# Projections of a graph network as chains, stages started by groups of five blocks

## Chip, cores and metric

The kernel runs on one core of one Trainium2 chip. The metric is device time in microseconds (us), the median of several runs. Below, TensorE is PE in the profile (its weight loads PEld), VectorE is DVE, ScalarE is ACT, GpSimd is POOL and SyncE is SP.

## Reference

Four graph layers follow one another on x of 3125 nodes x 64 features and 50,000 edges, each with its residual and a layer normalization:

```python
x = _layernorm(x + gnn0(x, src, dst, edge_weight, ...))   # 3 TAG layers, 2 hops each
x = _layernorm(x + gnn1(edge_index, x, edge_type_8, ...)) # 2 relational layers
x = _layernorm(x + gnn2(x, edge_index, ...))              # 2 hypergraph layers
x = _layernorm(x + gnn3(x, edge_attr, src, dst, ...))     # 2 message-passing layers

def _rgcn_layer(x, edge_index, edge_type, W, root, bias):
    h = einsum('nd,rdf->rnf', x, W)
    return segment_sum(h[edge_type, src], dst) + x @ root + bias
def _hypergraph_conv(x, node_idx, edge_idx, D_inv, B_inv, W, b):
    e = B_inv[:, None] * segment_sum((x @ W)[node_idx], edge_idx)
    return D_inv[:, None] * segment_sum(e[edge_idx], node_idx) + b
def _mpnn_layer(h, efeat, src, dst, W_msg, b_msg, W_app, b_app):
    m = relu(concatenate([h[src], efeat]) @ W_msg + b_msg)
    agg = segment_sum(m, dst)
    return relu(concatenate([h, agg]) @ W_app + b_app) + h
```

Everything is float32.

## The kernel before, in words

The nodes are held as NB = 25 blocks of 128, so a feature array is a tile of 128 partitions x 25 x 64. After a preparation (sorting of the edges, a weighted adjacency matrix) the work is a sequence of 14 passes, each a sum over edges or over rows of a matrix, with a seam between two passes:

- passes 0 to 5, dense, for the TAG layers: TensorE multiplies the 3200 x 3200 adjacency matrix as it streams in (L797, L821). This ends at 1968 us.
- passes 6 and 7, relational: GpSimd gathers one row of a table in DRAM for each edge by indirect DMA (L663, 416 gathers of 128 rows, into a ring of four groups of eight); TensorE adds them by 0/1 selection matrices that VectorE makes (L902, L1589). Beside this, TensorE counts edges for the hypergraph layers in PSUM banks 4 to 7 (L922, L924), ScalarE drains the counts (L1187 to L1191) and SyncE stores them.
- passes 8 to 11, hypergraph: TensorE multiplies with the stored count matrices, 25 rows each of 14 products (L873). The rows come as uint16 and are converted: in pass 8 by ScalarE alone (L1253), in the others half by ScalarE (L1256), half by VectorE (`second_halves`, L1794). At the end the transposed sums are turned back (L885).
- passes 12 and 13, message passing: gathers as in pass 6, plus the edge attributes, which SyncE loads (L593), TensorE turns and projects (L936, L946) and VectorE adds (L1607), with a ReLU on ScalarE (L1234).

Each seam does this: VectorE reads the sums from PSUM, adds biases and residual x, applies ReLU or `layernorm` (L1644 to L1654: nine steps over 128x1600 or 128x25), and signals `proj_in`. Then a projection runs in NG = 5 groups of GB = 5 blocks. TensorE turns five blocks by the identity into PSUM (`transpose`), ScalarE copies them to `xT` (`turn_out`, L1216), TensorE multiplies by the weights, VectorE drains the product (`drain_products`, or one of its relatives) and signals `product_out`. `project` (L991) does this strictly in turn with one slot of `xT` and one place in PSUM:

```python
for g in range(NG):
    # turn five blocks into bank 5; wait turned_sb (ScalarE's copy)
    # wait product_out of the last group; five products into bank 0 and 1
```

`project_relational` (rgcn1, L1018) turns group g + 1 before it multiplies group g. `project_beside_counts` (rgcn2, L1051) doesn't; VectorE copies its turned blocks itself (L1685, L1686), since banks 4 to 7 hold counts. The projections and their seams, in order: rgcn1 after pass 5, rgcn2 after 6, hyper1 after 7, hyper2 after 9, mpnn1 after 11, app1 and then mpnn2 after 12, app2 and the output after 13. Before passes 6 and 7 GpSimd stores the table in five parts (L652) and waits for them; before 12 and 13 SyncE stores it in one DMA (L588), for which GpSimd waits. In the end SyncE stores x (L597, L598).

The order of the work on each engine is that of the program text: every engine has one instruction stream, and all dependences are semaphore waits written by hand.

Of the kernel before, what the change touches and what calls it, by code (L numbers as in the profile page):

```python
# [14 lines left out]
P = 128  # L15
NODES = 3125
EDGES = 50000
F = 64
# [91 lines left out]
for _i, _p in enumerate(PROJ.values()):  # L110
    _p["index"] = _i
    _p["tr0"] = _tr
    _tr += NG * len(_p["k"])

# [20 lines left out]
def gnn_kernel(nc, a, out):  # L135
    ctx = ExitStack()
    with ctx:
# [291 lines left out]
        std_made = sem("std_made")  # L429
        out_stored = sem("out_stored")  # L430
# [50 lines left out]
        def _(sp):  # L481
# [84 lines left out]
            for g, n in enumerate(GATHERS):  # L566
# [29 lines left out]
            sp.wait_ge(table_made, len(GATHERS) + 1)  # L596
            sp.dma_start(out[0:FULLB * P, :].rearrange("(b p) f -> p b f", p=P), x[:, 0:FULLB, :]).then_inc(out_stored, 16)  # L597
            sp.dma_start(out[FULLB * P:NODES, :], x[0:LASTN, FULLB, :]).then_inc(out_stored, 16)  # L598
            sp.wait_ge(out_stored, 32)
# [3 lines left out]
        def _(pool):  # L603
# [42 lines left out]
            for g, n in enumerate(GATHERS):  # L646
# [8 lines left out]
                else:  # L655
                    pool.wait_ge(table_stored, 16 * (g - 1))
# [13 lines left out]
        def _(pe):  # L670
# [320 lines left out]
            def project(name, inputs, weights):  # L991
                q = PROJ[name]
                d = q["d"]
                pitch = 256 if d == 3 * F else d
                for g in range(NG):
                    m = q["index"] * NG + g
                    for k, (of, kd) in enumerate(zip(inputs, q["k"])):
                        t = q["tr0"] + g * len(q["k"]) + k
                        if g == 0 and k == 0:
                            pe.wait_ge(proj_in, q["index"] + 1)  # L1000
                        if t:
                            pe.wait_ge(turned_sb, t)
                        for b in range(GB):
                            last = nc.tensor.transpose(ps[0:kd, TR0 + b * P:TR0 + (b + 1) * P],
                                                       of[:, g * GB + b, 0:kd], ident[:, :])
                        last.then_inc(turned, 1)
                    pe.wait_ge(turned_sb, q["tr0"] + (g + 1) * len(q["k"]))
                    if m:
                        pe.wait_ge(product_out, m)
                    for b in range(GB):  # L1010
                        c0 = b * pitch
                        for k, (wk, kd) in enumerate(zip(weights, q["k"])):
                            last = nc.tensor.matmul(ps[:, c0:c0 + d], xT[0:kd, k, b * P:(b + 1) * P], wk,  # L1013
                                                    start=k == 0, stop=k + 1 == len(weights),
                                                    skip_group_check=True)
                    last.then_inc(product, 1)

            def project_relational(of):  # L1018
# [3 lines left out]
                def turn(g):  # L1022
                    t = q["tr0"] + g
                    if t:
                        pe.wait_ge(turned_sb, t)
# [5 lines left out]
                pe.wait_ge(proj_in, q["index"] + 1)  # L1031
# [19 lines left out]
            def project_beside_counts(of):  # L1051

                q = PROJ["rgcn2"]
                pe.wait_ge(proj_in, q["index"] + 1)
                for g in range(NG):
                    t = q["tr0"] + g
                    pe.wait_ge(turned_sb, t)
                    pe.wait_ge(product_out, q["index"] * NG + g)
# [4 lines left out]
                    pe.wait_ge(turned_sb, t + 1)  # L1063
                    for b in range(GB):
                        u = g * GB + b
# [47 lines left out]
        def _(act):  # L1113
# [87 lines left out]
            def turn_out(name):  # L1201
                q = PROJ[name]
                for g in range(NG):
                    for k, kd in enumerate(q["k"]):
# [4 lines left out]
                        if q["d2"]:  # L1209

                            to = g % 2
                            if m > 1:
                                act.wait_ge(product, m - min(g, 1))
# [679 lines left out]
```

## Time and profile before

| what | value |
|---|---|
| median of 3 runs | 4856.44 us (4855.47 to 4856.53) |
| profiled execution, its time | 4854.06 us |
| profiled execution, span | 4852.2 us |
| busy: PE, DVE, ACT, POOL | 77%, 30%, 23%, 50% |
| granted TensorE clock, mean | 0.669 |
| seam rgcn1, 1968.0 to 2047.6 | 79.6 us |
| seam rgcn2, 2589.3 to 2665.0 | 75.7 us |
| seam hyper1, 3246.8 to 3286.0 | 39.2 us |
| seam hyper2, 3447.0 to 3487.0 | 40.0 us |
| seam mpnn1, 3639.0 to 3690.0 | 51.0 us |
| seam app1 and mpnn2, 4222.0 to 4276.0 | 54.0 us |
| seam app2 and output, 4808.0 to 4852.2 | 44.2 us |

The profile shows one execution; its times count from the span's start. The granted clock is the share of the full 2.4 GHz that TensorE got: 0.50 is 1.2 GHz. In a timeline, idle before an instruction is given in brackets with what ended it.

### The profile page before, as it was taken

What the parts mean: (1) busy time and instruction counts of PE and PEld (TensorE: products, weight loads), DVE (VectorE), ACT (ScalarE), POOL (GpSimd) and SP (SyncE); (2) the same over time, 40 slices, a digit from 0 to 9 for tenths busy, and PEclk for the clock granted to TensorE, in tenths of its full rate; (3) what the DMA queues carried; (4) which work ended last, traced back from release to release, by engine and by line L of the source; (5) the groups of instructions that cost most, each with busy time, mean ns of one, the idle gap of its engine ahead of it and who ended that gap; (6) DMA issues with size and microseconds to landing.
All of it is one profiled execution on the core that took longest, in us unless ns stands there. A gap on an engine that the chain in (4) does not pass through costs nothing.

```text
span 4852.2 us, 72971 instructions
## 1 busy us (share of the span) xinstructions
PE 3712.5 (77%) x19714; PEld 2940.2 (61%) x19715; DVE 1438.6 (30%) x4770; ACT 1110.2 (23%) x2169; POOL 2438.3 (50%) x2482
## 2 busy tenths in 40 slices
PE   5500088899999899777777557879997999889996
PEld 4500066688496599555554445654556888778885
DVE  8500088740000100444442433431233222122222
ACT  3200036500000000013452663007441111111111
POOL 0777788777000000177771756740004777557774
PEclk8555589999999899655555555558895555555555
DMA  3300025559878888312233332136562222222222
GB/s 139 72 2 2 2 84 196 171 181 295 278 243 266 317 288 284 116 40 61 70 81 84 91 83 61 26 54 224 194 226 44 52 52 52 32 53 52 52 52 30
DMA packets 439576, 570.54 MB, mean 118 GB/s; under 512 B 262443, under 2 KB 286652, under 8 KB 433820
## 3 DMA queue, kind: packets, MB, share of 16 engines
q1 hardware_dynamic: 358588, 472.40, 30.9%
q0 software_dynamic: 79712, 82.19, 9.2%
q10 hardware_dynamic: 1152, 14.48, 0.7%
q8 instruction: 55, 0.90, 0.1%
q14 instruction: 69, 0.57, 0.0%
HBM read 440.99 MB, written 127.84 MB: 117 GB/s over the span
## 4 chain that ended last, share of the span: by engine, by line
PE 37%; POOL 36%; issue 13%; ACT 5%; DMA 4%; DVE 4%; ACTq 1%; POOLq 0%; SPq 0%; DVEq 0%
POOL arena L663 29%; PE ps L797 11%; POOL records_p L621 8%; PE ps L873 6%; PE ps L759 6%; PE ps L821 5%; DMA arena<-adj 2%; PE ps L1013 2%; ACT arena L1187 1%; PE ps L922 1%; ACT ps L1191 1%; PE ps L1067 1%; PE ps L1040 1%; DVE arena L1354 1%; DMA arena<-table,arena 1%
## 5 line engine op out<-in xcount | busy, mean ns | idle before, releaser
L663 POOL DMA_INDIRECT arena<-table,arena x1664 | 1580.2, 950 | 1082.5 <-DMA table<-arena 532.1
L902 PE MATMUL ps<-arena 128*128 128x64 f32 x3328 | 790.2, 426 | 234.3 <-ACT arena L1234 111.5
L902 PEld LDWEIGHTS ps<-arena 128*128 128x128 f32 x3328 | 733.1, 329 | 317.9 <-issue 306.1
L759 PE MATMUL ps<-arena 128*128 128x256 f32 x1456 | 343.4, 393 | 465.7 <-DVE arena L1543 417.8
L759 PEld LDWEIGHTS ps<-arena 128*128 128x128 f32 x1456 | 279.4, 196 | 530.7 <-issue 493.1
L797 PE MATMUL ps<-arena 128*128 x5000 | 573.0, 278 | 22.2 <-DMA arena<-adj 22.1
L797 PEld LDWEIGHTS ps<-arena 128*128 128x128 f32 x5000 | 569.6, 194 | 26.5 <-DMA arena<-adj 16.0
L642 POOL DMA_INDIRECT records_d<-arena,slot_d x391 | 464.3, 1187 | 121.2 <-issue 118.0
L621 POOL DMA_INDIRECT records_p<-arena,slot_p x391 | 379.5, 971 | 233.2 <-issue 123.1
L652 POOL DMA_DIRECT2D table<-arena x10 | 5.5, 551 | 919.6 <-DVE arena L1673 832.7
L922 PE MATMUL ps<-arena 128*128 128x256 bf16 x728 | 285.3, 392 | 182.3 <-ACT ps L1191 106.3
L946 PE MATMUL ps<-arena 64*128 64x64 f32 x1664 | 382.0, 421 | 2.2 <-ACT arena L1226 2.2
L1578 DVE TENSOR_SCALAR arena<-iota_b,arena 128x128 bf16<-128x128 bf16 x728 | 193.7, 267 | 602.7 <-PE ps L924 602.6
L946 PEld LDWEIGHTS ps<-arena 64*128 64x128 f32 x1664 | 362.5, 327 | 15.1 <-ACT arena L1226 3.1
L1589 DVE TENSOR_SCALAR arena<-iota_f,arena 128x128 f32<-128x128 f32 x1664 | 350.5, 301 | 0.0
L1607 DVE TENSOR_TENSOR arena<-ps,arena 128x512 f32<-128x512 f32 x104 | 71.9, 691 | 827.4 <-DMA arena<-table,arena 827.4
L924 PE MATMUL ps<-arena 128*128 128x128 bf16 x1456 | 305.9, 313 | 0.0
L1187 ACT ACTIVATE arena<-ps 128x256 uint16<-128x256 f32 x325 | 124.8, 384 | 762.1 <-PE ps L924 749.9
L873 PE MATMUL ps<-arena 128*64 128x512 f32 (+1 forms) x1400 | 287.9, 559 | 1.0 <-DVE arena L1794 0.2
L821 PE MATMUL ps<-arena 128*64 128x512 f32 (+7 forms) x1000 | 276.3, 436 | 4.3 <-DMA arena<-adj 4.0
L922 PEld LDWEIGHTS ps<-arena 128*128 128x128 bf16 x728 | 75.8, 104 | 335.9 <-issue 335.9
L1234 ACT ACTIVATE arena<-arena 128x512 f32<-128x512 f32 x104 | 65.5, 630 | 892.1 <-DVE arena L1607 892.1
(273 smaller groups left out, 3703.9 us busy)
## 6 DMA issues: line engine op xcount, KB each, us to landing
arena<-adj SPq DMA_DIRECT2D x750, 320.0 KB, 3.5
adj<-arena SPq DMA_DIRECT2D x25, 1600.0 KB
arena<-cnt_s SPq DMA_DIRECT2D x50, 800.0 KB, 4.4
arena<-cnt_d SPq DMA_DIRECT2D x50, 800.0 KB, 4.4
arena<-table,arena POOLq DMA_INDIRECT x1664
arena<-records_d SPq DMA_DIRECT2D x104, 256.0 KB, 3.1
records_d<-arena SPq DMA_DIRECT2D x16, 884.0 KB, 13.1
arena<-records_d ACTq DMA_DIRECT2D x8, 1768.0 KB, 9.8
```

The lines of the kernel that those rows point to most:

```text
L621: nc.gpsimd.indirect_dma_start(out=records_p, out_offset=bass.IndirectOffsetOnAxis(ap=slot_p[0:n, r:r + 1], axis=0), in_=recs[0:n, r, :], ...
L642: nc.gpsimd.indirect_dma_start(out=records_d, out_offset=bass.IndirectOffsetOnAxis(ap=slot_d[0:m, Q0[k] + j:Q0[k] + j + 1], axis=0), in_=r ...
L663: nc.gpsimd.indirect_dma_start(out=msg_ring[:, s, j * F:(j + 1) * F], out_offset=None, in_=tables[n], in_offset=bass.IndirectOffsetOnAxis( ...
L759: last = nc.tensor.matmul(ps[:, bass.ds(cols[j], SB)], to_f[s][:, j, :], from_f[s][:, j, :], start=False, stop=False, skip_group_check=True)
L797: last = nc.tensor.matmul(ps[:, c:c + P], adj_ring[:, j, k * P:(k + 1) * P], of[:, bass.ds(b, 1), :].rearrange("p a d -> p (a d)"), start= ...
L821: last = nc.tensor.matmul(ps[0:d, c0:c1], of[:, b, c:c + d], adj_ring[:, j, c0 - j * CHB * P:c1 - j * CHB * P], start=False, stop=False, s ...
L873: last = nc.tensor.matmul(ps[h * F:(h + 1) * F, q * BANK:q * BANK + c1 - c0], agg[:, b, 0:F], f_ring[:, r % FR, c0:c1], start=False, stop= ...
L902: last = nc.tensor.matmul(ps[:, bass.ds(c, d)], sel_ring[:, s, j, :], rhs, start=False, stop=False, skip_group_check=True)
L922: nc.tensor.matmul(ps[:, bass.ds(c, SB)], to, of, start=False, stop=False, skip_group_check=True)
L924: last = nc.tensor.matmul(ps[:, bass.ds(c + (SB + o * P), P)], of[:, o * P:(o + 1) * P], to, start=False, stop=False, skip_group_check=True)
L946: last = nc.tensor.matmul(ps[:, m0 + j * F:m0 + (j + 1) * F], attrT[:, j * P:(j + 1) * P], w_msge[l][:, :], start=True, stop=True, skip_gr ...
L1589: last = v.tensor_scalar(sel_ring[:, s, j, :], iota_f[:, 0:P], loc_dst[:, bass.ds(c0 + j, 1)], None, ALU.is_equal)
```

## The change

Four things are done. Projections other than the relational ones become chains: `project` turns the blocks of step k + 1 before it multiplies step k, with two slots of `xT` and turns and products in alternating pairs of banks; app1 and mpnn2 are one chain of ten steps. rgcn2 turns the next group between its second and third product. The operations that feed a projection (last product of the normalization, ReLU, copy of the sums) are split into five, each of which signals. After the sums of passes 12 and 13 the second turning waits for all five copies. Residuals (and the second hypergraph bias) are added to another term during a pass, ahead of VectorE's work for it. Tables of passes 12 and 13 and the output leave in five parts. `keep_busy` is defined and not called. The diff, cut to its core:

```diff
+CHAINED = {"hyper1": (4, 0), "hyper2": (0, 0), "mpnn1": (4, 0), "app1": (4, 0), "mpnn2": (4, NG), "app2": (4, 0)}
+READY = {name: k * NG for k, name in enumerate(n for n in PROJ if n != "mpnn2")}
+def turns_at(name, g):
+    base, pos = CHAINED[name]
+    return (base + 4 * ((pos + g) % 2)) % 8 * BANK
+def products_at(name, g):
+    return turns_at(name, g) + 2 * BANK
...
 # SyncE
-                    sp.wait_ge(table_made, g + 1)
-                    sp.dma_start(tables[n].rearrange("(p b) d -> p (b d)", p=P), t64.rearrange("p b d -> p (b d)"))\
-                        .then_inc(table_stored, 16)
+                    for k in range(NG):
+                        sp.wait_ge(product_out, PROJ["mpnn1" if g == 2 else "mpnn2"]["index"] * NG + k + 1)
+                        sp.dma_start(rows_out[:, k * GB:(k + 1) * GB, :], t64[:, k * GB:(k + 1) * GB, :])\
+                            .then_inc(table_stored, 16)
...
+            for k in range(NG):
+                sp.wait_ge(out_made, k + 1)
+                b0, b1 = k * GB, min((k + 1) * GB, FULLB)
+                sp.dma_start(out[b0 * P:b1 * P, :].rearrange("(b p) f -> p b f", p=P), x[:, b0:b1, :]).then_inc(out_stored, 16)
...
 # TensorE, project
+                def turn(k):
+                    name, of, _, g = steps[k]
+                    if name == "mpnn2":
+                        pe.wait_ge(product_out, m0 + g + 1)
+                    else:
+                        pe.wait_ge(proj_in, READY[name] + (NG if after_sums and g else g + 1))
+                    if k >= 2:
+                        pe.wait_ge(turned_sb, m0 + k - 1)
...
+                turn(0)
+                for k, (name, _, w, g) in enumerate(steps):
+                    if k + 1 < len(steps):
+                        turn(k + 1)
+                    pe.wait_ge(turned_sb, m0 + k + 1)
+                    if k >= 2:
+                        pe.wait_ge(product_out, m0 + k - 1)
...
 # TensorE, project_beside_counts
+                turn(0)
+                for g in range(NG):
+                    pe.wait_ge(turned_sb, m0 + g + 1)
                     for b in range(GB):
+                        if b == 2 and g + 1 < NG:
+                            turn(g + 1)
...
 # VectorE
-                step(v.tensor_tensor(x[:, :, :], z, wide_of(rstd[:, :]), ALU.mult))
+                for b in groups():
+                    v.tensor_tensor(x[:, b, :], z[:, b, :], rstd[:, b].unsqueeze(2).to_broadcast([P, GB, F]), ALU.mult)\
+                        .then_inc(done, 1)
...
             step(v.tensor_tensor(part[:, :, 0:F], part[:, :, 0:F], b_tag3[:, :].unsqueeze(1).to_broadcast([P, NB, F]), ALU.add))
+            step(v.tensor_tensor(part[:, :, 0:F], part[:, :, 0:F], x[:, :, :], ALU.add))
...
-            step(v.tensor_scalar(h64[:, :, :], h64[:, :, :], 0.0, None, ALU.max))
-            signal(proj_in)
+            for b in groups():
+                v.tensor_scalar(h64[:, b, :], h64[:, b, :], 0.0, None, ALU.max).then_inc(proj_in, 1)
             drain_beside_counts()
             signal(table_made)
+            dve.wait_ge(product_out, 2 * NG)
+            step(v.tensor_tensor(r64[:, :, :], r64[:, :, :], x[:, :, :], ALU.add))
             run_pass(7)
             v.tensor_tensor(h64[:, :, :], sums(7), r64[:, :, :], ALU.add).then_inc(acc_saved, 1)
             dve.wait_ge(acc_saved, 8)
-            step(v.tensor_tensor(h64[:, :, :], h64[:, :, :], x[:, :, :], ALU.add))
...
+                else:
+                    dve.wait_ge(proj_in, READY["hyper1"] + NG)
+                    step(v.tensor_tensor(x[:, :, :], x[:, :, :], b_hyp[1][:, :].unsqueeze(1).to_broadcast([P, NB, F]), ALU.add))
                 second_halves(2 * k + 1)
...
+            def sums_out(n, name):
+                for b in groups():
+                    v.tensor_copy(agg[:, b, 0:F], sums(n)[:, b, :]).then_inc(proj_in, 1)
+                dve.wait_ge(proj_in, READY[name] + NG)
+                signal(acc_saved)
...
             drain_products("mpnn2", message(1))
-            signal(table_made)
+            dve.wait_ge(product_out, NG * 7)
+            step(v.tensor_tensor(h64[:, :, :], h64[:, :, :], x[:, :, :], ALU.add))
             run_pass(13)
```

## Rows read from the trace of the kernel before

**Rows 1.** stretches: length, busy us (count) of PE, PEld, DVE, ACT, POOL, clock, DMA

```profile
1968.00:2047.60 79.60, 62.97 (x135) 31.94 (x132) 36.62 (x60) 5.80 (x10) 2.80 (x6) 0.53 0.20 83
2047.60:2589.30 541.70, 410.17 (x1924) 298.59 (x1922) 218.56 (x1126) 213.56 (x650) 397.09 (x416) 0.50 0.30 63
2665.00:3246.80 581.80, 410.24 (x1925) 298.65 (x1923) 219.45 (x1127) 211.72 (x644) 396.75 (x416) 0.50 0.28 58
```

**Rows 2.** GpSimd by line: busy, mean ns, idle before and what ended it

```profile
L663 POOL DMA_INDIRECT arena<-table,arena x1664 | 1580.2, 950 | 1082.5 <-DMA table<-arena 532.1 <-issue 501.6 <-PE ps L902 48.9
```

**Rows 3.** VectorE by line, the same columns

```profile
L1699 DVE COPY arena<-ps 128x320 f32<-128x320 f32 x10 | 4.9, 492 | 41.3 <-PE ps L1013 41.3
L1654 DVE TENSOR_TENSOR arena<-arena 128x1600 f32<-128x1600 f32 x4 | 7.3, 1825 | 0.1
L1758 DVE TENSOR_TENSOR arena<-arena 128x1600 f32<-128x1600 f32 x1 | 1.8, 1825 | 0.0
L1768 DVE TENSOR_SCALAR arena<-arena 128x1600 f32<-128x1600 f32 x1 | 1.0, 994 | 0.0
```

**Rows 4.** timeline (start, us, what, idle before): hyper1, then mpnn2

```profile
3261.01 1.28 PE L1004 MATMUL ps<-ident,arena 128*64 128x128 f32 x5 [14.18 <-DVEq L1657]
3263.07 2.50 PE L1013 MATMUL ps<-arena 64*128 64x128 f32 x10 [0.78 <-ACT arena L1216]
3265.50 1.27 PE L1004 MATMUL ps<-ident,arena 128*64 128x128 f32 x5
3283.53 0.49 DVE L1699 COPY arena<-ps 128x320 f32<-128x320 f32 x1 [3.99 <-PE ps L1013]
...
4248.08 1.28 PE L1004 MATMUL ps<-ident,arena 128*64 128x128 f32 x5 [1.13 <-DVEq L1657]
```

**Rows 5.** timeline of TensorE in the projection rgcn1

```profile
2008.67 1.27 PE L1027 MATMUL ps<-ident,arena 128*64 128x128 f32 x5
2009.88 8.90 PE L1040 MATMUL ps<-arena 64*128 64x512 f32 x10
2020.79 1.27 PE L1027 MATMUL ps<-ident,arena 128*64 128x128 f32 x5
```

**Rows 6.** timeline of TensorE in the projection rgcn2

```profile
2592.49 1.28 PE L1061 MATMUL ps<-ident,arena 128*64 128x128 f32 x5 [3.03 <-DVEq L1657]
2594.79 8.89 PE L1067 MATMUL ps<-arena 64*128 64x512 f32 x10 [1.03 <-DVEq L1687]
2606.39 1.25 PE L1061 MATMUL ps<-ident,arena 128*64 128x128 f32 x5 [0.67 <-DVE arena L1694]
2658.98 2.23 PE L1071 MATMUL ps<-arena 64*128 64x64 f32 x10
```

**Rows 7.** start of pass 11: VectorE's first halves, TensorE's first products

```profile
3566.86 2.70 DVE L1794 CAST arena<-arena 128x1536 f32<-128x1536 uint16 x3
3568.69 6.80 PE L873 MATMUL ps<-arena 128*64 128x512 f32 x29
```

**Rows 8.** DMA issues with KB each and median us to landing

```profile
cnt_d<-arena SPq DMA_DIRECT2D x25, 160.0 KB, 1.9
table<-arena SPq DMA_DIRECT2D x2, 800.0 KB, 3.9
```

**Rows 9.** timeline at the starts of passes 7 and 13: first sums, first addition

```profile
2677.03 1.97 PE L902 MATMUL ps<-arena 128*128 128x64 f32 x8 [9.84 <-DMA arena<-table,arena]
4286.98 0.69 DVE L1607 TENSOR_TENSOR arena<-ps,arena 128x512 f32<-128x512 f32 x1 [10.80 <-DMA arena<-table,arena]
```

**Rows 10.** timeline: turning back at the ends of passes 9 and 10

```profile
3448.47 8.90 PE L885 MATMUL ps<-ident,arena 128*128 128x64 f32 x50 [1.10 <-ACT arena L1258]
3559.09 5.79 PE L885 MATMUL ps<-ident,arena 128*128 128x64 f32 x50 [1.10 <-ACT arena L1258]
```

**Rows 11.** busy time in four us of rgcn1

```profile
1992.00:1996.00 4.00, 4.00 (x12) 2.44 (x11) 1.38 (x2) 0.00 (x0) 0.42 (x1) 0.50 0.01 4
```

**Rows 12.** the page's groups: the products of the four hypergraph passes

```profile
L873 PE MATMUL ps<-arena 128*64 128x512 f32 (+1 forms) x1400 | 287.9, 559 | 1.0 <-DVE arena L1794 0.2
```

More of the change, by code:

```diff
@@ L989, in run_pass @@
                 close_pass()
[L991 to L1009, printed above, removed]
-                    for b in range(GB):
[L1011 to L1015, printed above, removed]
@@ L1023, in turn @@
                     t = q["tr0"] + g
+                    pe.wait_ge(proj_in, READY["rgcn1"] + g + 1)
                     if t:
@@ L1053, in project_beside_counts, with turn @@
                 q = PROJ["rgcn2"]
[L1054 to L1058, printed above, removed]
+                m0 = q["index"] * NG
+                def turn(g):
+                    pe.wait_ge(proj_in, READY["rgcn2"] + g + 1)
+                    pe.wait_ge(product_out, m0 + max(g - 1, 0))
                     for b in range(GB):
@@ L1093, in _ @@
             run_pass(7)
-            project("hyper1", [x], [w_hyp[0][:, :]])
+            project([("hyper1", x, w_hyp[0][:, :])])
             pe.wait_ge(product_out, NG * 3)
@@ L1097, in _ @@
             hyper_pass(9)
-            project("hyper2", [h64], [w_hyp[1][:, :]])
+            project([("hyper2", h64, w_hyp[1][:, :])])
             pe.wait_ge(product_out, NG * 4)
@@ L1101, in _ @@
             hyper_pass(11)
-            project("mpnn1", [x], [flat(w_node[0])])
+            project([("mpnn1", x, flat(w_node[0]))])
             pe.wait_ge(product_out, NG * 5)
             run_pass(12)
-            project("app1", [agg], [w_appa[0][:, :]])
-            project("mpnn2", [h64], [flat(w_node[1])])
+            project([("app1", agg, w_appa[0][:, :]), ("mpnn2", h64, flat(w_node[1]))], after_sums=True)
             pe.wait_ge(product_out, NG * 7)
             run_pass(13)
-            project("app2", [agg], [w_appa[1][:, :]])
+            project([("app2", agg, w_appa[1][:, :])], after_sums=True)
         @block.scalar
@@ L1642, in wide_of, with groups, layernorm @@
                 return t.unsqueeze(2).to_broadcast([P, NB, n])
-            def layernorm(z, n):
+            def groups():
+                return [slice(g * GB, (g + 1) * GB) for g in range(NG)]
+            def layernorm(z, n, done):
                 step(v.tensor_reduce(mean[:, :], z, AX.X, ALU.add))
@@ L1757, in _ @@
             dve.wait_ge(acc_saved, 6)
[L1758 to L1760 removed]
+            layernorm(h64, 1, proj_in)
             drain_relational()
@@ L1774, in _ @@
             dve.wait_ge(acc_saved, 8)
-            step(v.tensor_tensor(h64[:, :, :], h64[:, :, :], x[:, :, :], ALU.add))
-            layernorm(h64[:, :, :], 2)
-            signal(proj_in)
+            layernorm(h64, 2, proj_in)
             wait_counts(dve)
```

90 lines of the change are left out of this document (45 added, 45 removed).

## The prediction

> **What bounds the kernel now.** I read first where each engine is busy by stretch, then what GpSimd waited for, then the timeline of the seven seams between passes, then the list of DMA issues. The result in one sentence: the passes keep their length, and the change works on the seams alone.
>
> Pass 6 runs from 2047.6 to 2589.3 us. TensorE is busy for 410 of its 542 us and GpSimd for 397, at a granted clock of 0.50 [rows 1]. GpSimd is what paces it: a gather takes 950 ns and 0.30 us pass before the next one (501.6 us over 1664 of them) [rows 2], so 416 gathers take about 520 us, in passes 6, 12 and 13 alike. Pass 7 has them too, and in it GpSimd waited 48.9 us for TensorE's sums [rows 2]. The change touches no instruction inside a pass. Between the passes nothing gathers: the sums must be read out, normalized, turned, multiplied, drained and stored before the next pass can begin, one engine after the other. The first such seam is 79.6 us long [rows 1]. All seven (rgcn1, rgcn2, hyper1, hyper2, mpnn1, app1 with mpnn2, app2 with the output) hold 384 us by the lengths in the table above, 8% of the span of 4852.2. All of it is on the path that sets the end, so what is saved there comes off the time in full, if the passes do not take it back.
>
> **The edits, priced.**
>
> Residuals and biases leave the seams. An operation over 128x1600 takes 1.83 us, or 1.86 with its gap [rows 3]. Four of them go: the residual at L1758, L1775 and L1852, and the second bias at L1819 (of pass 11 only). They come back as four additions during passes: into the layer's `part` before the chunks are taken, into `r64` before pass 7, into `x` before pass 11, into `h64` before pass 13.
>
> Stages begin by fives. The normalization's last product (L1654, 1.83 us) becomes five of 128x320. A copy of this size from PSUM takes 0.49 us [rows 3], which I take for the product as well. TensorE turns the first five blocks after 0.49 us instead of 1.83, which saves 1.33 us at each of rgcn1, hyper1 and mpnn1. The 0.99 us of ReLU [rows 3] fall to about 0.3 for the first five (a fifth, and an overhead), so 0.7 at rgcn2 and hyper2. The later fives are ready faster than TensorE asks for them, except where the sums leave PSUM (below).
>
> Chained projections. In hyper1 a group is: turning 1.28, wait for ScalarE's copy 0.78, products from 3263.07 until the next turning at 3265.50, that is 2.43, so 4.49 us; from 3261.01 to about 3283.5 for five, 22.5 us [rows 4]. In the chain the next turning stands where the wait was. What a turning costs when it isn't waited for is read in rgcn1, which already works so: 2009.88 minus 2008.67, 1.21 us, and its period is 12.12 us with no gap [rows 5]. So a chain of five takes 5 x 1.21 + 5 x 2.43 = 18.2 plus its fill, under 0.1, and saves 4.2 us. ScalarE's copy (under 0.8 us) and VectorE's drain (0.49 us, or two such in the layers with two outputs) are shorter than the 3.6 us of a step, and both get their own banks, so I cost them at nothing; without that cover a step would go back to 4.49.
>
> rgcn2 turns the next five between its second and third product. Its period falls from 13.90 (2606.39 minus 2592.49), with two waits of 1.03 and 0.67 in it [rows 6], to the 12.12 of rgcn1. Before, it lasts from 2592.49 to 2661.21, 68.7 us. After: 2.30 until the first product [rows 6], four periods, and one without its turning (12.12 - 1.21), that is 61.7. It saves 7.0.
>
> app1 with mpnn2. Before: 1.9 for the sums' copy, of 1600 columns like L1654 [rows 3], 22.5, a gap of 1.13 while VectorE signals [rows 4], and 22.5, so 48.0. After: the first turning starts at 0.6, but the second must wait until all five copies are out, because it writes where the sums were. Five copies end between 2.1 and 2.5, I take 2.3. From there nine turnings and ten products: 2.3 + 10.9 + 24.3 = 37.5. It saves 10.5. app2 likewise goes from 24.4 to 2.3 + 4.8 + 12.2 = 19.3 and saves 5.1.
>
> One edit costs. `x` += bias stands before VectorE's half of the conversions for pass 11. Now these begin at 3566.86 and TensorE's first product at 3568.69 [rows 7]. With 1.86 us ahead of them the first half is ready at 3566.86 + 1.86 + 0.96, about 3569.7: 1.1 us late. The other additions hide: VectorE's selections for pass 7 may come 1.86 us later, since TensorE's first sums wait 9.84 us for gathered rows, and in pass 13 VectorE itself waits 10.80 us [rows 9]; if that cover were gone each would cost its 1.86. The one into `part` falls into pass 4, whose sums VectorE only awaits. Pass 8 opens with ScalarE's own conversions; they follow its last copy of hyper1, which comes earlier than the products do, so TensorE still sets that start.
>
> Tables in parts. A table of 800 KB lands 3.9 us after its issue, a piece of 160 KB in 1.9 [rows 8]. Only the fifth part is waited for, so mpnn1 and mpnn2 start their gathers 2.0 us earlier each; SyncE issues the parts while the next group is multiplied, and the attribute loads behind them keep their place. Nothing (if the parts queue up) and 2.0 are the bounds. The output's first part leaves 1.33 us earlier and its last is ready 0.3 later than now: I take 1.3 for it, between 0 and 1.7.
>
> The sum, in us: rgcn1 1.86 + 1.33 = 3.2; rgcn2 0.7 + 7.0 = 7.7; hyper1 3.2 + 4.2 = 7.4; hyper2 0.7 + 4.2 - 1.1 = 3.8; mpnn1 3.2 + 4.2 + 2.0 = 9.4; app1 and mpnn2 10.5 + 2.0 = 12.5; app2 and output 5.1 + 1.86 + 1.3 = 8.3. Together 52.3. The profiled execution had a span of 4852.2 and took 4854.06; the median of the runs, 4856.44, is 2.4 above that. I take the gain off the median: 4804.
>
> What blurs it is the clock of TensorE in the hypergraph part. The same fifty products of turning back took 8.90 us at the end of pass 9 and 5.79 at the end of pass 10 [rows 10], depending on when the clock fell. Four such places can each shift by 3 us either way, and the starts of these passes by one or two. I give this 6 us, and 3 more to my estimated sizes: 4795 to 4813 for this case.
>
> **The rivals.**
>
> The chain brings the clock up from its lower level (1.2 GHz) to the upper (2.4), since TensorE no longer pauses in it. If it did, of the six groups' 109 us perhaps 90 would run at full rate, and from the pair of rows 10 a third is saved on them, 30 more, giving 4774. Against it: in rgcn1 TensorE was busy for 4.00 of 4 us at a granted clock of 0.50 [rows 11], and stayed so for 60 us, on operands of 64 rows as here. I give it 4%. The Trainium skill (TensorE: Matmul & The Clock Gate, Part 1) says that an array kept busy goes from half to full rate, which speaks for this rival; by that rule rgcn1 should have risen, and the trace does not agree.
>
> The chain doesn't overlap: a wait (for a drain, a bank, or ScalarE) falls back into step. Then 6 x 4.2 and the 7.0 of rgcn2 are lost, 32 us: 4836. Against it stands the gapless rgcn1 [rows 5]; its products are longer than a chain's, which is what speaks for it. 5%.
>
> The passes take some of it back. Pass 7 is partly paced by TensorE and ScalarE (the 48.9 us), and VectorE now starts it late. If the 1.86 us and a changed interleaving stick, 2 to 10 us are given back: about 4810. 8%, and inside my range.
>
> Slower than before: a hypergraph pass stays at half clock. Now the 1400 products of passes 8 to 11 take 287.9 us [rows 12], 72 a pass, at full clock after a few us of each. The change moves their starts and puts a pause of 1.1 us ahead of pass 11. If one pass never rose, it would cost about 70 us, and 4874 would result; it decides from three quarters of one pass on. Against it: the clock rose in all four passes, though each started after a slow or idle stretch, as it will again. 3%.
>
> **How the numbers follow.** The likeliest case, 4804, has 80%; the rivals above have 4, 5, 8 and 3. A range of 4793 to 4819 takes in the first case with its bounds and the third, and leaves out the rest. A measurement of this kernel can tell 0.2%, 10 us, from no change. The first four cases are all faster by more than that, apart from a remnant where the seams give less than a fifth of their sum: faster 0.94, same 0.03, slower 0.03.
>
> **What would show it.** In hyper1 and in the others the turning stands 3.6 us apart and no product waits for ScalarE (if they are still 4.5 apart, the second rival). rgcn2's period is 12.1. The ten groups between passes 12 and 13 end within 38 us of the sums' copy. The first gather of pass 12 comes 2.3 us after the last drain, not 4.2. Passes 6, 12 and 13 keep their lengths, and pass 7 its 582 us [rows 1]. A granted clock above 0.5 in a projection would mean the first rival; a seam that is shorter with the pass after it longer, the third. A total gain under 35 or over 65 us would make the forecast wrong.

## The result, and the profile after

| what | before | after |
|---|---|---|
| median of the runs | 4855.95 us (4855.35 to 4856.53, 4 runs) | 4798.24 us (4795.94 to 4803.94, 4 runs) |
| ratio, 95% interval | | 0.9883 (0.9866 to 0.9900) |
| profiled execution, span | 4852.2 us | 4796.8 us |
| granted TensorE clock, mean | 0.669 | 0.671 |

The time was predicted at 4804.0, in a range of 4793 to 4819. The gain is 57.7 us between these medians. The same pair was timed once more: 4859.71 (7 runs) against 4798.28 us (4 runs), a gain of 61.4 us and a ratio of 0.9878 (0.9861 to 0.9895).

The windows come first, one for each stretch of [rows 1], in the same columns: length, busy us and count of PE, PEld, DVE, ACT and POOL, granted clock, DMA. The last two are cut out of the chains of hyper1 and of app1 with mpnn2.

```profile
1962.90:2039.00 76.10, 62.40 (x131) 31.93 (x132) 35.03 (x63) 5.80 (x10) 2.79 (x6) 0.53 0.21 86
2039.00:2580.20 541.20, 410.32 (x1924) 298.44 (x1922) 218.68 (x1126) 213.80 (x651) 396.25 (x416) 0.50 0.30 63
2648.30:3230.80 582.50, 410.55 (x1925) 298.78 (x1925) 222.01 (x1136) 211.82 (x644) 397.70 (x416) 0.50 0.28 58
...
3246.00:3250.00 4.00, 4.00 (x18) 3.08 (x16) 0.49 (x1) 0.69 (x1) 0.00 (x0) 0.50 0.00 0
4200.00:4204.00 4.00, 4.00 (x19) 3.27 (x18) 0.98 (x2) 0.98 (x2) 0.00 (x0) 0.50 0.01 4
```

Pass 6 keeps its length (541.2 us against 541.7) and pass 7 too (582.5 against 581.8). The seam rgcn1 has gone from 79.6 to 76.1. In the chains TensorE is busy for 4.00 of 4 us, still at a clock of 0.50.

TensorE's timeline in hyper1, which answers to [rows 4]. L1033 is the turning, L1045 the product (groups that touch are printed as one row):

```profile
3241.69 2.34 PE L1033 MATMUL ps<-ident,arena 128*64 128x128 f32 x10 [10.93 <-DVE arena L1685]
3243.96 2.50 PE L1045 MATMUL ps<-arena 64*128 64x128 f32 x10
3246.39 1.27 PE L1033 MATMUL ps<-ident,arena 128*64 128x128 f32 x5
3247.59 2.50 PE L1045 MATMUL ps<-arena 64*128 64x128 f32 x10
3250.02 1.27 PE L1033 MATMUL ps<-ident,arena 128*64 128x128 f32 x5
...
3254.86 4.63 PE L1045 MATMUL ps<-arena 64*128 64x128 f32 x20
```

Only the first turning waits. No product has a bracket any more; before, each had [0.78 <-ACT]. The turnings stand 3.63 us apart (3250.02 minus 3246.39), where a group had taken 4.49. The idle time ahead of the first turning is 10.93 us where it was 14.18: 3.25 us less. Of these, 1.86 are the residual; the other 1.39 come from the normalization's last product, of which only the first fifth is now awaited.

TensorE's timeline in rgcn2, for [rows 6]; the turning now stands between the second and third product:

```profile
2596.92 3.72 PE L1103 MATMUL ps<-arena 64*128 64x512 f32 x4
2600.58 1.27 PE L1092 MATMUL ps<-ident,arena 128*64 128x128 f32 x5
2601.78 5.49 PE L1103 MATMUL ps<-arena 64*128 64x512 f32 x6
2607.06 2.23 PE L1109 MATMUL ps<-arena 64*128 64x64 f32 x10
2609.09 3.72 PE L1103 MATMUL ps<-arena 64*128 64x512 f32 x4
```

The period is 2609.09 minus 2596.92, 12.17 us, against 13.90.

The timeline of VectorE, then of TensorE, where the sums of pass 12 come out and app1 begins:

```profile
4188.89 2.08 DVE L1870 COPY arena<-ps 128x320 f32<-128x320 f32 x5 [4.64 <-PE ps L803]
...
4189.44 1.28 PE L1033 MATMUL ps<-ident,arena 128*64 128x128 f32 x5 [0.61 <-DVE arena L1870]
4191.03 1.27 PE L1033 MATMUL ps<-ident,arena 128*64 128x128 f32 x5 [0.31 <-DVE arena L1870]
4192.23 2.50 PE L1045 MATMUL ps<-arena 64*128 64x128 f32 x10
4194.66 1.27 PE L1033 MATMUL ps<-ident,arena 128*64 128x128 f32 x5
```

The first turning starts after one of the five copies (L1870), the second waits 0.31 us for the fifth, and from there on nothing waits. Both layers are one chain of 3.63 us a step.

The start of pass 11 on VectorE, then on TensorE, for [rows 7]; L1851 is the addition of the bias that now stands there:

```profile
3535.65 1.82 DVE L1843 TENSOR_TENSOR arena<-ps,arena 128x1600 f32<-128x1600 f32 x1 [6.07 <-PE ps L906]
3537.52 1.82 DVE L1851 TENSOR_TENSOR arena<-arena 128x1600 f32<-128x1600 f32 x1
...
3540.48 1.12 PE L894 MATMUL ps<-arena 128*64 128x512 f32 x2 [1.08 <-DVE arena L1829]
```

From the end of pass 10 (3535.65) to the first product are 4.83 us, with a wait of 1.08 for VectorE.

The list of DMA issues, for [rows 8]:

```profile
table<-arena SPq DMA_DIRECT2D x10, 160.0 KB, 1.8
```

A piece lands in 1.8 us, against 1.9 for the 160 KB in [rows 8] and 3.9 for the table in one. The first gather of pass 12 comes 2.05 us after the last drain of mpnn1 (3654.15 to 3656.20), where it had been 4.15 (3686.01 to 3690.16).

The seams, each from VectorE's first reading of the finished sums to the first gather or product of the next pass (or to the span's end), beside the prediction's terms. (The table ahead of the prediction has longer seams, as for hyper2 and mpnn1 it counts the turning back as well.)

| seam | before | after | saved | predicted |
|---|---|---|---|---|
| rgcn1 | 79.35 | 76.09 | 3.3 | 3.2 |
| rgcn2 | 75.66 | 68.05 | 7.6 | 7.7 |
| hyper1 | 39.07 | 31.15 | 7.9 | 7.4 |
| hyper2, with pass 11's start | 33.55 | 29.22 | 4.3 | 3.8 |
| mpnn1 | 43.52 | 33.51 | 10.0 | 9.4 |
| app1 and mpnn2 | 53.12 | 40.02 | 13.1 | 12.5 |
| app2 and output | 44.04 | 35.31 | 8.7 | 8.3 |
| together | | | 55.0 | 52.3 |

The spans differ by 55.4 us, almost the same, because two other differences cancel. Up to the end of pass 5, in code that the change barely touches, the profiled execution of after is 5.3 us ahead; a second profile of the kernel before is ahead by 6.0 there (its span is 4847.8), so this is not the change. And the passes give 4.9 back, of which 4.3 lie in pass 11: 82.2 us in place of 77.9. There the fifty products of turning back took 8.79 us, and 5.79 before; the rest is told where the bias is moved back to pass 8.

### The profile page after: what moved, and what is told of

It is laid out like the page before. It is cut to its first block, busy times and chain, and to the rows that moved or that the text cites. A ratio compares the mean times of both kernels' runs of the same rounds, so it can differ in the third digit from the quotient of the medians.

```text
span 4796.8 us, 72994 instructions
## 1 busy us (share of the span) xinstructions
PE 3705.4 (77%) x19701; PEld 2939.3 (61%) x19715; DVE 1442.5 (30%) x4802; ACT 1110.4 (23%) x2169; POOL 2438.1 (51%) x2482
## 4 chain that ended last, share of the span: by engine, by line
PE 38%; POOL 37%; issue 13%; ACT 5%; DVE 4%; DMA 3%; ACTq 1%; POOLq 0%; DVEq 0%; SPq 0%
POOL arena L684 29%; PE ps L818 11%; POOL records_p L642 8%; PE ps L894 6%; PE ps L780 6%; PE ps L842 5%; PE ps L1045 1%; DMA arena<-adj 1%; ACT arena L1223 1%; PE ps L943 1%; ACT ps L1227 1%; PE ps L1103 1%; PE ps L1071 1%; DVE arena L1383 1%; DMA arena<-table,arena 1%
## 6 DMA issues: line engine op xcount, KB each, us to landing
records_d<-arena SPq DMA_DIRECT2D x16, 884.0 KB, 13.1
```

## The experiments

My theory was that of the prediction: each of the four edits saves on its own what its term says, on the path through a seam. The rivals for a right total were that a term is an accident (of the clock, or of what moved with it), and that the clock plays another part than I gave it. Four runs undo one edit each; the starts by fives were undone in no run. A run of which only one execution was timed is read by its seams, as its total moves by several us with chance.

### Both kernels once more

> The changed kernel as it is, a second time. In the first profile its pass 5 ended 5.3 us earlier than that of the kernel before, though almost nothing changes ahead of it. If this is chance (dense passes waiting for their matrix), the end of pass 5 moves by some us between the two profiles of the same kernel, while the seams stay within 0.3 us. If it belongs to the change, it is again near 1962.9. The time: 4795 to 4805.

> The kernel before, a second profile. By chance as above, its pass 5 ends anywhere from 1962 to 1970; if the 5.3 us belong to the change, at 1968 again. Its seams keep their lengths in either case.

Measured: 4798.28 us for the changed kernel (4 runs), beside 4859.71 for the kernel before (7 runs, 4849.15 to 4863.91), whose second profiled execution took 4849.67 us. Each seam of the two repeats is within 0.04 us of its first profile. What differs between profiles of one kernel is the dense part (6.0 us) and the hypergraph passes, where the four turnings back took 28.9 us in the first profile of before ([rows 10] has two of them) and 30.5 in the second, each of them 5.79 or 8.4 to 9.7.

### The chains undone

```diff
-                turn(0)
                 for k, (name, _, w, g) in enumerate(steps):
-                    if k + 1 < len(steps):
-                        turn(k + 1)
+                    turn(k)
                     pe.wait_ge(turned_sb, m0 + k + 1)
```

> Only the chains are undone: a step is turned and multiplied before the next is turned; banks, parts and the rest stay. By my theory each of the 30 steps goes from 3.64 back to 4.49 us, 25 us in all, ratio to before about 0.993. By the rival that the gain lies in the start by fives and not in the chain, the time hardly moves.

Measured: 4826.13 us (4821.94 to 4831.84), ratio to the kernel before 0.9937 (0.9918 to 0.9956). The timeline of TensorE in hyper1 has the wait back:

```profile
3245.70 2.50 PE L1043 MATMUL ps<-arena 64*128 64x128 f32 x10 [0.78 <-ACT arena L1243]
3248.13 1.27 PE L1033 MATMUL ps<-ident,arena 128*64 128x128 f32 x5
3250.18 2.50 PE L1043 MATMUL ps<-arena 64*128 64x128 f32 x10 [0.77 <-ACT arena L1243]
```

A step is 4.48 us again. The seams grew by 4.66, 4.67 and 4.65 (hyper1, hyper2, mpnn1), 8.4 (app1 with mpnn2) and 4.2 (app2): 26.5 us together, and the medians differ by 27.9. About half of the 55.0 us that the seams gained is this one edit, and it lies where the theory has it.

### rgcn2 in step

```diff
-                turn(0)
                 for g in range(NG):
+                    turn(g)
                     pe.wait_ge(turned_sb, m0 + g + 1)
                     for b in range(GB):
-                        if b == 2 and g + 1 < NG:
-                            turn(g + 1)
...
```

(the turning waits for the drain of the last group again, and VectorE's copies of turned blocks stand in the same order)

> Only rgcn2 is undone: each group is turned when the last is drained. By my theory the seam before the first gather of pass 7 grows by 7 us (period 12.1 back to 13.9), and pass 7 keeps its length; by the rival that pass 7 gives back, it grows and pass 7 shrinks by part of it.

Measured: one run, 4810.38 us. The seam is 74.68 us in place of 68.05, 6.6 longer, and pass 7 keeps its length (582.2 us against 582.5). The span is 11.7 us longer; 4.2 of the rest lie in pass 10, whose turning back took 9.80 us here and 5.79 in the profile of after.

### The bias of pass 11 added ahead of pass 8 again

```diff
+                    dve.wait_ge(proj_in, READY["hyper1"] + NG)
+                    step(v.tensor_tensor(x[:, :, :], x[:, :, :], b_hyp[1][:, :].unsqueeze(1).to_broadcast([P, NB, F]), ALU.add))
                 second_halves(2 * k)
...
-                else:
-                    dve.wait_ge(proj_in, READY["hyper1"] + NG)
-                    step(v.tensor_tensor(x[:, :, :], x[:, :, :], b_hyp[1][:, :].unsqueeze(1).to_broadcast([P, NB, F]), ALU.add))
                 second_halves(2 * k + 1)
```

> The addition of the bias to x is moved from the start of pass 11 to that of pass 8, where VectorE has nothing to convert. By my theory the time from the end of pass 10 to the first product of pass 11 goes from 4.83 back to 3.77 us, and nothing else changes; if it is not this addition that delays pass 11, it stays at 4.8.

Measured: one run, 4802.74 us. The start of pass 11 came back to 3.77 us after the end of pass 10 (3539.91 to 3543.68), from 4.83. The time was not lower, and the span was 4.1 us longer; the four turnings back took 36.3 us in this execution and 33.4 in that of after, a difference of chance. Without them, the rest of pass 11 is 73.2 to 74.1 us in the six profiles with the addition at its start (after, its repeat, and four experiments), and 72.2 to 72.6 in the four without (the kernel before twice, this one, and the one with the residuals back). The clock comes up later behind the longer pause, as windows at the start of pass 11 show, first of after, then of this kernel:

```profile
3541.00:3544.00 3.00, 3.00 (x10) 0.88 (x8) 1.07 (x2) 0.00 (x0) 0.00 (x0) 0.50 0.90 290
3546.00:3549.00 3.00, 3.00 (x18) 1.49 (x16) 0.96 (x1) 1.07 (x1) 0.00 (x0) 0.99 1.00 408
```

After is still at 0.50 up to 3.5 us behind its first product (3540.48); this kernel is at 0.99 from 2.3 us behind its own (3543.68). So the edit costs 1.1 us of start, and about another 1 in the products. But this second cost does not always reach the length of the pass. Turning included, pass 11 took 82.2 us in all six profiles in which its turning back was slow (8.7 to 9.6 us), four of them with the addition and two without; where the turning back took 5.80 us, it was 79.9 and 79.7 us with the addition and 78.0 twice without.

### Residuals and biases back in the seams

```diff
-            step(v.tensor_tensor(part[:, :, 0:F], part[:, :, 0:F], x[:, :, :], ALU.add))
...
             dve.wait_ge(acc_saved, 6)
+            step(v.tensor_tensor(h64[:, :, :], h64[:, :, :], x[:, :, :], ALU.add))
...
-            dve.wait_ge(product_out, 2 * NG)
-            step(v.tensor_tensor(r64[:, :, :], r64[:, :, :], x[:, :, :], ALU.add))
```

(and the same for the other two residuals and the second bias)

> The four additions go back from the passes into the seams; all else stays. By my theory rgcn1, hyper1, mpnn1 and app2 grow by 1.86 us each and pass 11 starts 1.06 us earlier: 6.4 us in all. By the rival that VectorE's late start in pass 7 stretches that pass, pass 7 is shorter here by up to 2 us.

Measured: one run, 4794.38 us, so no slower. The seams did grow, each by one operation: rgcn1 by 1.86, hyper1 by 1.86, mpnn1 by 1.86 and the last by 1.85 us, and the start of pass 11 fell by 1.06. That makes 6.4 us more, and yet the span is 4.3 us shorter. The turnings back took 27.0 us in place of 33.4, and pass 5 ended 2.1 us earlier (chance, or the addition that pass 4 no longer has; not told apart). These two (6.4 and 2.1) and the second effect in pass 11 (1.2) make 9.7 of the missing 10.7. A term of this size is read from its seam; one execution's total can't show it.

### Tables and output in one DMA each

```diff
-                    for k in range(NG):
-                        sp.wait_ge(product_out, PROJ["mpnn1" if g == 2 else "mpnn2"]["index"] * NG + k + 1)
-                        sp.dma_start(rows_out[:, k * GB:(k + 1) * GB, :], t64[:, k * GB:(k + 1) * GB, :])\
+                    sp.wait_ge(product_out, PROJ["mpnn1" if g == 2 else "mpnn2"]["index"] * NG + NG)
+                    sp.dma_start(rows_out, t64).then_inc(table_stored, 16)
```

(and the same for the output; GpSimd waits for the one DMA of each table)

> Tables of passes 12 and 13 and the output leave in one DMA each, all else stays. By my theory the first gather comes 4.2 us after the last drain instead of 2.3, twice, and the end comes 1.3 us later: 5 us. If the fifth part queues behind the four before it, the parts gain less than 1 us each and this kernel is as fast as the changed one.

Measured: one run, 4809.06 us. The seams mpnn1 and app1 with mpnn2 grew by 2.07 and 2.11 us, the last by 1.6: 5.8 in all. The table lands after 3.9 us again, and the first gather comes 4.12 us after the last drain. The span is 10.4 us longer; the other 4.6 lie outside the seams, 4.2 of them in pass 10, whose turning back took 9.10 us in place of 5.79.

### TensorE kept busy in three pauses

The kernel after defines `keep_busy(n, bank)`, n products of zeros 128x512 into a PSUM bank that nobody reads. Here it is called ahead of three projections, while VectorE normalizes.

```diff
+            keep_busy(44, 7)
             project_relational(x)
...
+            keep_busy(32, 7)
             project([("hyper1", x, w_hyp[0][:, :])])
...
+            keep_busy(44, 0)
             project([("mpnn1", x, flat(w_node[0]))])
```

> TensorE multiplies zeros into a free bank during the normalizations ahead of rgcn1, hyper1 and mpnn1 (44, 32 and 44 products of 128 rows and 512 columns in bf16), so that it does not idle for 11 to 13 us before them. By my theory the granted clock falls to 0.5 again on the projections' operands of 64 rows, whatever came before: the three projections keep a step of 12.1 and 3.64 us, and hyper1 and mpnn1 save at most 2 us each on their first steps. By the rival (a busy TensorE keeps the upper clock, and it was the pause that lost it) rgcn1 falls from 60 to about 35 us and the chains from 18.2 to about 11: 35 to 40 us in all.

Measured: one run, 4763.69 us. The windows of this kernel, in rgcn1, in the pause ahead of hyper1, and in hyper2, which had no zeros ahead of it:

```profile
1980.00:1984.00 4.00, 4.00 (x16) 2.06 (x15) 3.24 (x5) 0.00 (x0) 0.00 (x0) 1.00 0.00 0
3210.00:3214.00 4.00, 4.00 (x21) 1.80 (x19) 3.90 (x4) 0.00 (x0) 0.00 (x0) 1.00 0.97 394
3410.00:3414.00 4.00, 4.00 (x18) 3.19 (x18) 0.69 (x2) 0.69 (x1) 0.00 (x0) 0.50 0.00 0
```

And TensorE's timeline in rgcn1, for [rows 5]:

```profile
1978.93 4.56 PE L1071 MATMUL ps<-arena 64*128 64x512 f32 x10
1983.33 1.25 PE L1077 MATMUL ps<-arena 64*128 64x96 f32 x10
1984.51 0.74 PE L1059 MATMUL ps<-ident,arena 128*64 128x128 f32 x5
1985.17 4.56 PE L1071 MATMUL ps<-arena 64*128 64x512 f32 x10
```

The same ten products that took 8.90 us take 4.56, and the period is 1985.17 minus 1978.93, 6.24 us in place of 12.12. The seam rgcn1 is 48.4 us long, and 76.1 after the change. hyper1's step is 1.98 us. The three seams are shorter by 27.7, 8.7 and 7.9 us, 44.2 together, and the span by 35.0: pass 5 ended 3.0 us later in this execution, and pass 10 took 4.2 us more, with a slow turning back. This overturned the expectation: I had held that operands of 64 rows bring the clock down whatever went before. They don't. Each of these three projections started at the upper level (2.4 GHz) and kept it to its end; in the changed kernel they start at the lower (1.2 GHz) and stay there, even rgcn1, which fills TensorE for 60 us.

Where the clock went in the changed kernel, its windows at the end of pass 5 and in the pause ahead of rgcn1 show:

```profile
1955.00:1961.00 6.00, 6.00 (x56) 6.00 (x56) 0.00 (x0) 0.00 (x0) 0.00 (x0) 1.00 0.76 254
1963.00:1967.00 4.00, 0.00 (x0) 0.00 (x0) 3.90 (x4) 0.00 (x0) 0.00 (x0) 1.00 0.00 0
1967.00:1971.00 4.00, 0.00 (x0) 0.00 (x0) 3.93 (x3) 0.00 (x0) 0.00 (x0) 0.58 0.00 0
1971.00:1977.00 6.00, 2.40 (x10) 1.42 (x10) 3.93 (x8) 0.91 (x2) 0.00 (x0) 0.50 0.00 0
```

TensorE came out of the pass at 1.00, stood idle, and was at 0.50 before the first turning. Ahead of hyper1 it is another matter: pass 7 itself runs at 0.50, and there the zeros bring the clock up. Windows of the kernel with zeros, at the end of pass 7 and in the zeros:

```profile
3202.00:3205.00 3.00, 2.80 (x16) 1.90 (x15) 0.00 (x0) 0.13 (x1) 0.00 (x0) 0.50 0.00 0
3207.00:3209.00 2.00, 2.00 (x5) 0.69 (x5) 1.97 (x2) 0.00 (x0) 0.00 (x0) 0.50 0.33 86
3209.00:3212.00 3.00, 3.00 (x13) 1.28 (x12) 2.93 (x3) 0.00 (x0) 0.00 (x0) 0.87 0.85 290
```

### Zeros in every seam

Besides the zeros of the last run:

```diff
                                  skip_group_check=True).then_inc(sums_done, 1)
+                keep_busy(4, 4)
...
+            pe.wait_ge(acc_saved, 7)
+            keep_busy(16, 0)
             project_beside_counts(h64)
...
+            keep_busy(14, 0)
             project([("hyper2", h64, w_hyp[1][:, :])])
...
+                            else:
+                                keep_busy(12, 4)
                             sum_group(n, i, s)
```

(the first stands at the end of each hypergraph pass, the last ahead of the last group of passes 12 and 13; the bias is added ahead of pass 8)

> TensorE multiplies zeros in every seam's pause (44, 32 and 44 of 128x128 ahead of rgcn1, hyper1 and mpnn1 as before, and now 16 ahead of the products of rgcn2, 14 ahead of hyper2, 12 ahead of the last group of the sums of passes 12 and 13 and 4 ahead of the turning of those sums), and the addition of the bias stands ahead of pass 8 again. Theory (the clock is lost in the pause and a projection keeps the one that it starts with): rgcn2 falls from a period of 12.17 us to about 6.2 as rgcn1's did, so its seam from 68 to about 44 us; hyper2's step from 3.6 to 2.0, its seam from 22 to 15; app1 with mpnn2 from 40 to about 22, the end from 35 to 27; the first products of passes 12 and 13 may start at 1.00 as well. Together with the 35 us of the run that kept three seams busy, the span is 4700 to 4725. Rival (a projection that is long or wide falls by itself whatever came before): rgcn2 and app1 start at 1.00 and end at 0.50, and the span is above 4745. A third outcome, too many zeros: the seam's first product is late and idle time stands behind the zeros, 1 to 3 us for each seam.

Measured: one run, 4718.06 us, a span of 4716.2. rgcn2's seam went to 45.7 us, hyper2's step to 1.98, and the four turnings back took 5.79 or 5.80 us each. Three places stayed at a clock of 0.50, each behind a gap, as TensorE's timeline ahead of mpnn1 shows:

```profile
3544.06 9.45 PE L1018 MATMUL ps<-zeros 128*128 128x512 bf16 x43
3556.77 2.34 PE L1036 MATMUL ps<-ident,arena 128*64 128x128 f32 x10 [3.26 <-DVE arena L1694]
3559.04 2.50 PE L1048 MATMUL ps<-arena 64*128 64x128 f32 x10
```

The zeros now ran at full rate and ended 3.26 us too early, and mpnn1 ran at the lower level. The same gap ahead of hyper1 was 2.17 us, and hyper1 kept the upper one. In app1 the first turning took 1.28 us already, with waits of 0.50 us ahead of the last sums and 0.61 ahead of the turning; in app2 the first took 0.74 and the second, behind a wait of 0.85 us, 1.27. The total lies in the expected range (4700 to 4725) partly by luck: the gains of app1 with mpnn2 and of app2 that it counted on did not come, and the turnings back, which it did not price, took 23.2 us together in place of 33.4.

### The gaps filled

58 zeros ahead of mpnn1, 34 in place of 32 ahead of hyper1, 14 ahead of the last group of passes 12 and 13, and 3 each ahead of the first turning of app1 and app2 and between their first two:

```diff
+                if after_sums:
+                    keep_busy(3, 7)
                 turn(0)
                 for k, (name, _, w, g) in enumerate(steps):
+                    if after_sums and k == 0:
+                        keep_busy(3, 7)
                     if k + 1 < len(steps):
```

> As the run with zeros in every seam, with the three places mended where its clock was 0.50: 58 zeros in place of 44 ahead of mpnn1 (3.26 us had stood idle behind them), 14 in place of 12 ahead of the last group of the sums of passes 12 and 13, and 3 zeros each ahead of the first turn of app1 and of app2 and between their first two turns, where 0.6 and 0.3 to 0.85 us stood idle. Theory (a pause loses the clock, the projections' own work keeps it): mpnn1's step goes from 3.64 to 1.98 us, app1 with mpnn2 too, app2 too: 8, 15 and 7 us, so a span of 4685 to 4700, and a median of the timed runs within 10 us of it. Rival (the clock falls in app1 and app2 for another reason than the pause): their seams stay at 3.64 a step and the span is 4705 to 4715. The added zeros may themselves delay each of these seams by under 1 us.

Measured: median 4701.54 us (4692.16 to 4724.65, 5 runs), ratio to the kernel before 0.9685 (0.9664 to 0.9706). The profiled execution has a span of 4690.2, as expected; the median lies 11.3 us above it, a little more than the 10 expected. TensorE's timeline in app1:

```profile
4105.40 0.81 PE L1018 MATMUL ps<-zeros 128*128 128x512 bf16 x3
4106.15 0.74 PE L1036 MATMUL ps<-ident,arena 128*64 128x128 f32 x5
4106.72 0.81 PE L1018 MATMUL ps<-zeros 128*128 128x512 bf16 x3
4107.74 0.74 PE L1036 MATMUL ps<-ident,arena 128*64 128x128 f32 x5 [0.21 <-DVE arena L1882]
4108.40 1.38 PE L1052 MATMUL ps<-arena 64*128 64x128 f32 x10
```

app1 with mpnn2 went from 40.0 to 24.1 us, mpnn1 from 33.5 to 25.6, and app2 with the output from 35.3 to 27.7. This is the fastest kernel of the study, about 97 us below the change and 161 below the kernel before; about 1 us of this is the bias, which it adds ahead of pass 8. Its runs spread over 32 us, those of after over 8. Only the fastest was profiled; which seams lost the clock in the others was not seen.

### In step, with zeros in every seam

The chains are undone as in the first experiment, in the kernel with zeros in every seam (not in the one with the gaps filled): does the chain still pay when the clock is up?

> The chains undone (each five blocks turned only when their own product is next) together with the zeros of the first run that kept every seam busy: does the change still pay when TensorE has its upper clock? A step would be the turn 0.74, the wait for the copy 0.78 and the product 1.38, 2.9 us in place of 1.98. If the wait for the copy (0.77 us in each step at the lower clock) is what the chain hides, the saving a step is the same 0.8 to 0.9 us at either clock, and the span is 4735 to 4745. Rival: the waits in each step lose the clock again, the steps come back to 4.48 us, and the span is above 4755.

Measured: one run, 4765.31 us. The rival held. TensorE's timeline in hyper1:

```profile
3196.48 1.38 PE L1046 MATMUL ps<-arena 64*128 64x128 f32 x10 [0.78 <-ACT arena L1252]
3197.78 1.04 PE L1036 MATMUL ps<-ident,arena 128*64 128x128 f32 x5
3199.60 2.50 PE L1046 MATMUL ps<-arena 64*128 64x128 f32 x10 [0.78 <-ACT arena L1252]
3202.04 1.27 PE L1036 MATMUL ps<-ident,arena 128*64 128x128 f32 x5
3204.08 2.50 PE L1046 MATMUL ps<-arena 64*128 64x128 f32 x10 [0.78 <-ACT arena L1252]
```

The first product takes 1.38 us, the second turning 1.04, between its two values of 0.74 and 1.27, and from there every product takes 2.50. The waits of 0.78 us in each step cost the clock after one step. With the chain, in the same seam and behind the same zeros, all steps ran at 1.98 us. In the five seams with a chain it is worth 26.5 us at the lower clock, and 40.9 in the kernel with zeros (the single spans differ by 47, 4763.4 against 4716.2 us), since it also lets the clock stay up. The difference comes from hyper1 and hyper2, 11.5 and 12.2 us in place of 4.7 each; mpnn1, app1 with mpnn2 and app2 run at the lower level in both kernels.

## Why the prediction was right, and where its reasons were not

**The path.** It said that passes keep their length and the gain lies in the seams in full. The seams gave 55.0 us, 2.7 more than the sum had. Right, for passes 6 to 10, 12 and 13, which moved by under 1 us each; pass 11 did not keep its length (4.3 us more). That the spans differ by 55.4, so close to the seams, is luck, as the 4.9 us that passes gave back met 5.3 us of chance ahead of pass 6. Between medians the gain was 57.7 us, and 61.4 when timed again.

**The chain.** The step was forecast at 3.64 (1.21 + 2.43) and is 3.63. The undone chains cost 26.5 us, where the prediction had 4.2 for each of the six groups, 25.2. The price of a turning that nobody waits for, read in rgcn1, held in another projection. hyper1 and mpnn1 saved 0.5 and 0.6 us more than their terms: undone, a chain of five costs 4.7, not 4.2. It lasts 17.8 us (3241.69 to 3259.49) where 18.2 were forecast, as two turnings in a row take 2.27 instead of 2.42 and the last two groups of products 4.63 instead of 4.86.

**rgcn2** was to save 7.0 by its order and 0.7 by its ReLU in parts. It saved 7.6, and 6.6 of them vanished with the order.

**The starts by fives** are shown by subtraction alone. The four runs that undo an edit take back 45.4 of the 55.0 us; 9.6 are left. In rgcn1, hyper1 and mpnn1 what is left is 1.4 us each, forecast 1.33; in rgcn2 1.0 and in hyper2 0.7, forecast 0.7 each; the last 3.7 are in app1 with mpnn2 and in app2, where the sums are copied in fives.

**The sums in fives** (app1 and app2): the second turning waits for the fifth copy, and starts 2.14 us after the sums begin to be copied (4188.89 to 4191.03), 2.3 forecast. app1 with mpnn2 saved 13.1 for 12.5, app2 with the output 8.7 for 8.3.

**Residuals.** Each is 1.86 us in its seam. None of the moved additions comes back in a pass by more than pass 7's 0.8, and even that is no clear number: a kernel with the same addition had 581.9 us.

**The bias ahead of pass 11** was forecast at 1.1 us, and its start was 1.06 late. The term was mis-sized: the products behind it take another 1 us, of which the whole pass shows nothing where its turning back is slow.

**Tables in parts**: 2.0 each forecast, 2.07 and 2.11 measured; the output 1.3 against 1.6.

**The clock as a blur**: four turnings back were given 3 us each. In ten profiles of kernels without zeros behind these passes, twelve of the forty took 5.79 us and the others 8.4 to 9.9, in no order that follows the edits. The four together took 27.0 to 37.3 us. The forecast, 6 us either way, priced this about right, and it makes a single pair of profiles some us uncertain, as the residuals' experiment shows.

**The first rival** did not come: the chain stayed at 0.50 (windows above). But the reason for its low chance was wrong. I refused it because rgcn1 had been busy at 0.50 for 60 us "on operands of 64 rows as here". The operands are not what forbids the upper clock: with a busy engine ahead of it the same rgcn1 ran at 1.00. The rows that I cited [rows 11] showed that this work does not raise the clock; I read them as showing that it cannot have it. The rival was also priced too low: the pair of [rows 10] gave a third, but the slower of its two turnings back began at the upper level too (a granted clock of 1.00 from 3448.5 to 3450.5 us, 0.50 from 3451 to 3457). A step of the chain went from 3.63 to 1.98 us, 45% less, which on the prediction's 90 us would be 41 and not 30. In the pause of 10.9 us ahead of rgcn1 the granted clock fell from 1.00 to 0.50 (windows above). The Trainium skill (TensorE: Matmul & The Clock Gate, Part 1) says that an idle array goes back to half rate; the trace agrees. By its other rule, which the prediction weighed, a busy array goes to full rate: zeros of 128x512 in bf16 did this here, the float32 products of 64 rows in rgcn1 did not, in 60 us.

## What to carry to other kernels

Look at each projection for a wait for the copy between turning and product; the turning of the next group fits there, and its price can be read beforehand from a loop that already works so. Between two busy stretches, look at the granted clock on both sides of the pause: a short stage that begins at the lower level may stay there, and here idle engine time spent on products of zeros gave more (about 97 us) than all the edits of the change. Read a term of a few us in its own stretch of the trace, against a second profile of the same kernel, and not in the total.

## What the chip showed that I had not expected

A projection of float32 products of 64 rows, with no wait in its steps, ran at whichever level of the clock it began with: rgcn1 at 0.50 with TensorE busy for 4.00 of 4 us, and at 1.00 behind zeros. Whether the number of rows, the type or the mix with turnings makes the difference was not tried apart.

A gap doesn't always cost the clock. One gap of 2.17 us ahead of a gapless chain left it at the upper clock, one of 3.26 us did not, and gaps of 0.78 us, repeated in each step of 2.9 us, lost it after the first step. The length of one gap does not decide it alone: in the kernel with zeros in every seam the granted clock was 1.00 in the last sums ahead of app1 (4107 to 4109 us) and 0.50 in its first two turnings (4110 to 4113), with no idle time between but 0.61 us ahead of the first and 0.31 ahead of the second.

Turning back at the end of a hypergraph pass follows a wait of 1.10 us for ScalarE. With the wait filled by four products of zeros the fifty products took 5.79 or 5.80 us in all twelve places of three profiles; without, 5.79 in twelve places of forty.
